# Order of instructions in the slot loops of ScalarE, VectorE and TensorE of an attention-and-experts layer

### What is the reference?

```python
x = L0_attn_x                                     # (4, 512, 128)
qkv = einsum('bsi,oi->bso', x, w_qkv)             # 16 heads of 8
allowed = (j <= i) & (i - j < 64)
attn = softmax(where(allowed, q @ k.T / sqrt(8), -inf))
x = layernorm(x + (attn @ v) @ w_out.T + b_out)
topv, topi = top_k(x @ gate_w + gate_b, 2)        # 8 experts
probs = softmax(topv)
out = sum over e of (probs * (topi == e)).sum(-1) * expert_e(x)
x = layernorm(x + out)
```

### Which lines change?

Instructions of three engines change places within a slot; none is added or taken away. On ACT, key_slots comes straight behind keys in even slots (save the first, slot -2), ahead of strips and exps(t, 1), and rows_of_tops comes straight behind exps(t, 1), ahead of values, queries and gap_of_two. On DVE, denominators comes ahead of the routing's places, divide behind their first step, and the other three steps last. On PE, ranks moves from ahead of queries, tops_T and strips_T to behind them.

```diff
--- before.py
+++ after.py
@@ -853,14 +853,18 @@
                     tokens_T(unit_at(t, 3))
                 if t[1] % 2 == 0 and has(s, -2, STEPS - 4):
                     keys(unit_at(t, 2))
+                    if s != -2:
+                        key_slots(unit_at(t, 2))
                 if has(s, 1, STEPS):
                     strips(later(t, -1))
                 if has(s, 0, STEPS - 1):
                     exps(t, 1)
+                if has(s, -1, STEPS - 2):
+                    rows_of_tops(later(t, 1))
                 if s == -2:
                     eng.wait_ge(k_lo, 1)
                     store_keys(eng, 0).then_inc(k_out, 16)
-                if t[1] % 2 == 0 and has(s, -2, STEPS - 4):
+                if s == -2:
                     key_slots(unit_at(t, 2))
                 if s == -2:
                     eng.wait_ge(k_out, 16)
@@ -872,8 +876,6 @@
                     queries(unit_at(t, 3))
                 if has(s, 3, STEPS + 2):
                     gap_of_two(later(t, -3))
-                if has(s, -1, STEPS - 2):
-                    rows_of_tops(later(t, 1))
 
             run_slots(eng, slot)
 
@@ -1181,17 +1183,16 @@
                     mark_picked(route_t)
                 if t[1] % 2 and has(s, -3, STEPS - 5):
                     split_queries(unit_at(t, 3))
-                if routes:
-                    places_of_experts(route_t)
-                    places_of_chosen(route_t)
-                if routes:
-                    sum_places(route_t)
                 if divides:
                     denominators(out_t)
                 if routes:
-                    whole_places(route_t)
+                    places_of_experts(route_t)
                 if divides:
                     divide(out_t)
+                if routes:
+                    places_of_chosen(route_t)
+                    sum_places(route_t)
+                    whole_places(route_t)
                 if s == EARLY + 3:
                     early_table()
 
@@ -1478,14 +1479,14 @@
                     shifted_scores(t, 1)
                 if t[1] % 2 == 0 and has(s, 0, STEPS - 2):
                     values(unit_at(t, 0), s == STEPS - 2)
-                if has(s, 3, STEPS + 2):
-                    ranks(later(t, -3))
                 if odd:
                     queries(unit_at(t, 3))
                 if has(s, -1, STEPS - 2):
                     tops_T(later(t, 1))
                 if out_t is not None:
                     strips_T(out_t)
+                if has(s, 3, STEPS + 2):
+                    ranks(later(t, -3))
 
             run_slots(eng, slot)
```

### Where does the old version spend its time?

The page is one execution under the profiler, slowest core; times in us unless marked ns, Lnnn a source line. Parts: engine busy times, 40 slices in busy tenths (PEclk is TensorE's granted clock), DMA queues, the critical chain, the costliest instruction groups (busy, mean ns, idle before and its releaser), DMA issues.

```text
span 337.3 us, 8063 instructions
## 1 busy us (share of the span) xinstructions
PE 259.8 (77%) x1935; PEld 183.1 (54%) x1935; DVE 194.9 (58%) x680; ACT 156.8 (46%) x426; POOL 167.4 (50%) x306
## 2 busy tenths in 40 slices
PE   2468887987879888689957996969999999997000
PEld 1246665665656656566734665546666677665000
DVE  5663445544555545455483777637777777775082
ACT  3536766644765546655532472414444443433033
POOL 6765022553445545446675457434455555555241
PEclk9999999997998979899985899879999999999655
DMA  5552425365483746738643011231111111100332
GB/s 142 159 152 82 146 73 148 97 188 166 129 239 120 201 141 167 216 102 232 204 154 79 11 32 40 73 80 31 46 45 45 42 47 43 44 27 16 129 150 94
DMA packets 33989, 36.52 MB, mean 108 GB/s; under 512 B 4972, under 2 KB 30062, under 8 KB 33824
## 3 DMA queue, kind: packets, MB, share of 16 engines
q1 hardware_dynamic: 30864, 29.69, 30.7%
q0 software_dynamic: 2336, 4.37, 4.0%
q10 hardware_dynamic: 752, 2.03, 1.8%
HBM read 25.48 MB, written 11.05 MB: 108 GB/s over the span
## 4 chain that ended last, share of the span: by engine, by line
PE 57%; DVE 11%; issue 9%; ACT 9%; DMA 5%; POOL 4%; SPq 3%; DVEq 1%; ACTq 0%; POOLq 0%
PE bank L1569 9%; PE bank L1541 8%; PE bank L1532 6%; PE bank L1378 5%; PE bank L1398 4%; PE bank L1348 4%; PE bank L1384 4%; ACT q_quarters L784 3%; PE bank L1564 2%; PE bank L1323 2%; ACT k_slots L800 2%; PE bank L1557 2%; PE bank L1419 2%; PE bank L1356 2%; DMA w_up<-expert_out 2%
## 5 line engine op out<-in xcount | busy, mean ns | idle before, releaser
L718 POOL DMA_INDIRECT expert_out<-probs,tile_x x39 | 38.9, 998 | 51.9 <-DVE probs L1251 46.9
L815 ACT ACTIVATE probs<-bank 128x512 f32<-128x512 f32 x64 | 36.2, 598 | 22.4 <-PE bank L1384 21.5
L1348 PE MATMUL bank<-k_slots,q_quarters 128*128 128x384 f32 x64 | 27.6, 462 | 23.3 <-ACT top_rows L821 12.3
L1256 DVE TENSOR_TENSOR w_rows<-bank,b_up 128x512 f32<-128x512 f32 x39 | 26.9, 690 | 31.5 <-PE bank L1569 31.4
L669 POOL DMA_INDIRECT routed<-rows,place x32 | 33.2, 1038 | 21.8 <-issue 16.6
L1569 PE MATMUL bank<-w_up,x_unit 128*128 x78 | 43.8, 646 | 0.0
L970 DVE TENSOR_REDUCE top<-bank 128x4 f32<-128x384 f32 x64 | 34.5, 549 | 14.5 <-PE bank L1356 11.7
L1541 PE MATMUL bank<-w_gate,x_all 128*128 x156 | 41.7, 391 | 0.5 <-DVE v_aug L1245 0.5
L896 ACT COPY x_unit<-bank 128x128 f32<-128x128 f32 x39 | 10.3, 265 | 58.8 <-PE bank L1549 58.8
L1532 PEld LDWEIGHTS bank<-w_down,xT 128*128 128x128 f32 x156 | 20.7, 191 | 30.8 <-issue 30.8
L1378 PE MATMUL bank<-q_stack,k_stack 128*128 128x256 f32 x128 | 32.3, 335 | 0.4 <-ACT top_rows L821 0.4
(11 more groups left out here) (183 smaller groups left out, 558.0 us busy)
## 6 DMA issues: line engine op xcount, KB each, us to landing
k_stack<-k_scratch SPq DMA_DIRECT2D x28, 160.0 KB
q_stack<-q_scratch SPq DMA_DIRECT2D x62, 64.0 KB
tile_x<-routed SPq DMA_DIRECT2D x39, 65.0 KB, 1.8
k_scratch<-k_parts SPq DMA_DIRECT2D x7, 320.0 KB, 2.3
q_scratch<-q_parts SPq DMA_DIRECT2D x8, 256.0 KB, 2.1
w_up<-in_L_ffn_w_dram SPq DMA_DIRECT2D x16, 128.0 KB, 3.0
w_gate<-in_L_ffn_wg_dram SPq DMA_DIRECT2D x8, 256.0 KB, 3.2
b_up<-in_L_ffn_b_dram SPq DMA_DIRECT2D x2, 1024.0 KB, 6.3
```

The lines of the kernel that those rows point to most:

```text
L718: eng.indirect_dma_start(expert_out, bass.IndirectOffsetOnAxis(ap=tile_x[i][:, P:P + 1].bitcast(I32), axis=0), y[i][:, :], None, bounds_ch ...
L815: eng.activation(probs[t[1] % 2][a][:, 512 * h:512 * h + 512], t_bank[h][:, :], ACT.Exp).then_inc(probs_ready, 1)
L1256: eng.tensor_tensor(up[:, :, :].rearrange("p a n -> p (a n)"), up_bank[:, :], of_expert(b_up, e[0]), ALU.add).then_inc(up_ready, 1)
L1348: eng.matmul(scores, q_quarters[i][:, b, :, :], k_slots[i][:, :, QB * b:QB * b + REACH], start=True, stop=False, skip_group_check=True)
```

### How long did it take before?

| what | value |
|---|---|
| median of three runs | 339.09 us (338.79 to 339.99) |
| profiled execution: its time, its span | 339.05 us, 337.3 us |
| busy PE, PE weight loads | 259.8 us (77%), 183.1 us (54%) |
| busy DVE, POOL, ACT | 194.9 us (58%), 167.4 us (50%), 156.8 us (46%) |
| granted TensorE clock, mean of the span | 0.916 |
| chain that ended last | PE 57%, DVE 11%, issue 9%, ACT 9%, DMA 5%, POOL 4%, SPq 3% |

### Did it help?

| what | before | after |
|---|---|---|
| median | 338.94 us (337.87 to 339.99, 4 runs) | 318.69 us (316.30 to 319.65, 4 runs) |
| profiled execution: its time, its span | 339.05 us, 337.3 us | 318.42 us, 316.6 us |
| busy PE | 259.8 us | 253.0 us |
| granted TensorE clock, mean | 0.916 | 0.922 |

What follows compares the result with a forecast made beforehand. No engine is full in the attention slots; PE's order bounds them through hand-overs at the slots' ends. About 10 us of waits, 2 of clock and 2 of earlier pairs, less 3.5 given back: net about 10.5, so 328.5 us, range 320 to 335.

Steps and rivals of the forecast that it cites:

- The step on the clock: Even attention slots run at granted clock 0.84, odd at 1.00; without the odd slot's long end wait perhaps 2 us return.
- The sum of the waits: PE's waits, 88 to 172 us: 6.0 for the maxima copy, 1.9 key slots, 2.0 of 3.4 picked; about 10 us saved.
- two unit pairs: Two more pairs of attention slots before 88 us, claimed to save another 2 us.
- 1.4 us of picked: PE's ranks waits 3.4 us for picked, 88 to 172 us; 2.0 saved, a part stays at the slot's end.
- What is given back: On ACT, next slot's exponentials queue behind query quarters, projection behind those: about 0.6 us in each of six pairs, 3.5 us.
- The key slots in ScalarE's gap: Key slots, 1.91 us, fall into ACT's 2.34 us gap waiting for the weighted values, costing the strips nothing.
- The way to the other side: ACT's exponentials hand back the whole gain, later places delay POOL's scatter and the norm: about 341 us; slower had chance 0.06.

### Why the prediction had the side right and the size wrong

The prediction was 328.5 us with a range of 320 to 335 us; measured were 318.7 us against 338.9 us. What the change does is what was forecast: it takes away TensorE's waits at the ends of the slots. The gain of 20.2 us was twice the 10.5 us of the sum.

**Main cause.** The three moves took away hand-overs for which TensorE waited. Up to the end of the attention slots 19.8 us went, and the experts' part stayed the same within 0.9 us. Of the 19.8 us 13.0 are TensorE's waits: its idle time in the slots fell from 38.2 to 25.2 us. Before, it waited 1.2 to 1.95 us at the end of seven odd slots for ScalarE's copy of the maxima, which stood behind 1.7 us of query quarters; 0.4 to 0.8 us at the end of even slots for the key slots, the scaled keys that ScalarE writes; and up to 1.4 us in nine slots for picked, the routing's choice of experts from VectorE, which TensorE's ranks read ahead of other work. Another 3.4 us are the clock: the time lost to a granted clock under 1.00, summed over the slots, fell from 6.8 to 3.4 us. The last 3.4 us are busy time for the same matmuls: 0.8 us of it is the start, where the matmuls took the times of the lower level until about 28 us before and 25 us after, which was not shown to be the change's doing; 2.6 us were not settled.

**The step on the clock** (the clock falls behind the long wait at the odd slot's end, and without that wait perhaps 2 us come back) was right in its mechanism and somewhat small, 2 us against 3.4. With the order of before and nothing but unused matmuls in the wait at the odd slots' ends, no window showed a clock under 1.00, the keys' projection behind the wait took 0.70 us instead of 1.27, and the kernel took 331.4 us instead of 338.5. So the fallen clock cost 7 us before; the change got half of it back, since new waits made the clock fall elsewhere, once behind 2.0 us of wait for VectorE's split of the maxima in the first slots and once behind 1.7 us for the key stacks, which are loaded from DRAM. The Trainium skill, in "TensorE: Matmul & The Clock Gate", section "HAM oscillation — how this bites in real kernels", tells of a loop whose waits for transfers let the clock fall to half each time round, so that each block of matmuls starts slow. The trace of the kernel before agrees, with waits for another engine in the place of transfers: behind waits of 1.70 to 1.95 us the granted clock fell in each of the four even slots from 78 to 150 us, to a mean of 0.83.

**The sum of the waits** is the step that failed. It was taken from one stretch, 88 to 172 us, where about 10 us were to be saved, with 2 us added for two unit pairs ahead of it: 12 us in all. Over all slots, the waits for the copy (12.7 us), for picked (5.6 us) and for the key slots (2.3 us, without a first one of 3.5 us that the change leaves) and those without a releaser at the same matmul (3.7 us) come to 24.3 us, and all but 0.3 us of it went. Of these, 11.6 us lay ahead of 88 us, where 2 us had been put:

```profile
PE bank L1348 <- ACT top_rows L821: 6.4, 4, 1.9
...
PE bank L1348 <- ACT k_slots L800: 3.9, 2, 3.5
PE bank L1348 <- issue: 2.6, 2, 1.5
PE bank L1446 <- DVE picked L1059: 2.2, 3, 1.4
```

There were four waits for the copy there, not two, and by the sum's own rate (10 us in some four pairs) two pairs would have been 5 us already. In the stretch itself 12.7 us went instead of 10: 1.4 us of picked was to stay, and nothing stayed; the rest are two waits that the sum left out.

**What is given back** was sized at 3.5 us and put at ScalarE, where exponentials would queue behind the query quarters, and the projection behind them. That did not come: TensorE waited 0.4 us for ScalarE's copy of the heads, and ScalarE waited for TensorE ahead of its exponentials. Given back were 8.1 us for the key stacks, a load from DRAM that TensorE never waited for before, and 2.3 us more for the split of the maxima. 24.0 - 8.1 - 2.3 = 13.6 us, against 13.0 us of idle time measured. So 10.4 us were given back instead of 3.5, and at another place, but 24.0 us instead of 12 had been taken.

**The key slots in ScalarE's gap.** That they would fill time in which ScalarE had waited for TensorE, and cost the copy of the strips nothing, was right: they take 1.92 us, and the strips follow 0.02 us behind them. **The way to the other side** (ScalarE's exponentials and a later scatter on GpSimd hand the whole gain back) did not come either; TensorE's wait for GpSimd's rows is 0.5 us in all.

**Terms that don't add.** The sum gave each wait a price of its own. The runs show that the moves hang together in both directions. With one undone, the kernel lost little: 2.7 us without the move of the copy, 0.4 without that of ranks and of VectorE's order, 5.3 without that of the key slots, 8.4 of 20 in all (the first two are within the intervals), since the waits for the key stacks shrank by 4.6 to 8.1 us at the same time. With one made alone, it gained little: 1.5% for the copy (interval 0.6 to 2.4), 2.7% for the key slots (1.5 to 3.9), but 6.2% for these two together (5.2 to 7.2). The copy alone moved the long wait to the end of the even slot (1.7 to 1.8 us for the key slots, where it was 0.4 to 0.8 us), and with the clock that fell behind it 10.3 us were lost. So no share of the 20 us belongs to one move. Ranks alone was not tried, nor VectorE's order by itself. With the other two moves made, the two of them add nothing that can be measured; with the copy alone made, they bring the ratio from 0.985 to 0.952.

### What carries over to other kernels?

Where an in-order engine hands a small result to TensorE, put that hand-over ahead of the long work for a later stage; and try all hand-overs of a slot together, since here one alone shifted the wait to the next. Price a wait of TensorE by its length and by what the matmuls behind it take at the lower clock: compare the busy time of the slot behind the wait with that of the same work elsewhere at 1.00. Sum a wait over all of its occurrences, and ask what arrives next when it goes: here loads from DRAM, 3.6 to 5.1 us behind their last issue. A wait that can't be removed can be filled: matmuls whose output nothing reads took 2.5% off the kernel before.

### What did the runs show of the hardware?

The clock fell behind waits of TensorE that were short, and their length alone doesn't decide it. In the kernel before it fell behind waits of 1.70 to 1.95 us, but not behind two of 1.65 us; with the copy alone it fell behind 1.71 to 1.77 us, but not behind two others of 1.77 us, and it fell in one case behind 1.03 us with the copy put back. The same pair of matmuls then took 0.76 to 0.78 us instead of 0.48. With the key slots put back it fell behind a wait of 1.79 us and stayed at 1.00 behind a longer one of 1.88 us:

```profile
69.89 0.44 PE L1347 MATMUL bank<-k_slots,q_quarters 128*128 128x384 f32 x1 [1.79 <-ACT k_slots L800]
...
70.69 0.78 PE L1377 MATMUL bank<-q_stack,k_stack 128*128 128x256 f32 x2
```

```profile
88.49 0.44 PE L1347 MATMUL bank<-k_slots,q_quarters 128*128 128x384 f32 x1 [1.88 <-ACT k_slots L800]
...
89.16 0.48 PE L1377 MATMUL bank<-q_stack,k_stack 128*128 128x256 f32 x2
```

What else decides was not settled.

The key stacks are read by TensorE 3.6 to 5.1 us behind the start of the last issue of their load, in the six slots of the kernel after that wait for them. In one, the chain that ended last has

```profile
85.46 0.42 SPq L427
85.92 4.01 DMA k_stack<-k_scratch
...
90.05 0.50 PE bank L1379 x2
```

That issue itself comes late: in this slot SP's queue first issues eight loads of the query stacks, from 78.41 to 84.33 us.
